# Routing each batch by itself in a decoder layer with a mixture of experts

## The chip, the cores and the metric

The kernel runs on one core of a Trainium2 chip. The metric is device time in microseconds (us) of one execution. Three runs of the kernel before took 1116.57, 1119.63 and 1120.16 us; the median is 1119.63.

## The reference

One decoder layer over x (4 batches x 512 tokens x 256) with a context of 4 x 1024 x 256: causal self-attention, cross-attention, and a mixture of 8 experts, each followed by a residual sum and a layer norm.

```python
x = layernorm(x + attn(x, x, x, sa_..., causal=True), ln1_g, ln1_b)        # 16 heads of 16
x = layernorm(x + attn(x, ctx, ctx, ca_..., causal=False), ln2_g, ln2_b)
x = layernorm(x + moe(x), ln3_g, ln3_b)

def moe(x):                                   # 2048 tokens, D = 256, FF = 1024, E = 8, K = 2
    topw, topi = top_k(softmax(x @ rw + rb), 2);  topw = softmax(topw)
    h  = gelu(x @ w1[e] + b1[e])              # erf form, for each expert e
    eo = h @ w2[e] + b2[e]
    return sum over the token's two experts of topw * eo
```

With the inputs that the reference draws, the first three batches send 613 rows to expert 0 and 538 to expert 1; all four send 794 and 726.

## The kernel before

**Attention.** A unit of work is four heads of one batch, self or cross (B = 4 batches, 4 units each, `UNIT_LIST`). Self-attention of batch b + 2 is interleaved with cross-attention of batch b. For each unit the kernel forms the row maxima (`max`: TensorE multiplies, VectorE reduces, L999 and L1200; GpSimd splits the maxima in parts, L879; SyncE puts them into the query stack, L775), then the scores transposed, with the maximum subtracted (`score`, L1026, ScalarE's Exp, L1143) and the weighing of the values (`weigh`, L1041). After a batch's last unit come transposes (`att_turn`), the output projection and the residual (`out`, L1063, L1233), the layer norm (`stats`, `norm`) and, behind cross-attention, the router (`route`, L1095, L1319).

**The order** of all these steps is one list, `ORDER`. A planner (`Planner`, L91) writes it from estimated costs: at each point it takes, of several tracks, the step that can start soonest by its books, with ranks for ties. All engines go through this one list, each taking its own part of every step, so each engine's program is in a fixed order; TensorE holds two result slots for VectorE (`VS = 2`) and three for ScalarE (`AS = 3`). A few steps are put in by hand after the planning (L175 to L187).

**Routing.** `Routing.choose` (L684) takes the two best experts of each token on VectorE (`max`, `max_index`, one-hot sums), TensorE ranks the rows of each expert by two products with triangles and ones (`rank`, L698, L699), and `Routing.place` (L701) turns that into row numbers in `slots_dram`, where each expert has a stretch of `CAP` rows. Each step on VectorE waits for the one before it. GpSimd then scatters tile by tile and choice by choice (128 rows each) with indirect DMAs. Before, batches 0 to 2 (12 tiles) are chosen and placed together after batch 2's router, and their 24 scatters are put behind the following weighings, two at a time (L175 to L181); batch 3's four tiles are done at the end (`place_last`, L1479) with 8 scatters more.

**Early tiles.** Experts 0 and 1 start on rows of the first three batches ahead of the rest: up to `EARLY_TILES = 4` tiles of 128 rows each. Here both have four. Once all 24 scatters and the padding stores have landed, SyncE loads the tiles one after the other (L793, with two more behind them), then b1 and b2 (L798, L799). An expert's tile: VectorE copies the row tile and its transpose (`copy_row`, `copy_column`), TensorE multiplies by w1 (L1436, eight parts) while ScalarE applies Gelu with b1 (L1450), TensorE transposes the next row tile (L1426) and multiplies by w2 (L1444), VectorE adds b2 (L1476), GpSimd scatters the result to tokens (L807). Around batch 3's end the order is: `out`, `stats`, `norm`, all four tiles of expert 0, then transposes and router of batch 3, its choosing, ranking and placing, then all four tiles of expert 1. Gelu's table is loaded by a warm-up (L1163) that waits for b1 and b2; TensorE's first tile waits for that warm-up (`gelu_done`). The last norm multiplies by gamma and adds beta on VectorE (L1252 to L1260); all other norms do so on GpSimd.

**Main tiles.** Then the other 28 tiles run over all eight experts (L1594), and the weighted sum of each token's two results with the last norm ends the kernel. At the hand-over VectorE waits for the last early token store (L1646) before it copies the first main rows.

## Time and profile before

| | |
|---|---|
| median of three runs | 1119.63 us |
| the profiled execution | 1118.63 us |
| its span (first to last instruction) | 1116.9 us |
| TensorE busy | 1022.3 us (92%) |
| ScalarE, VectorE, GpSimd busy | 589.3, 563.2, 306.8 us |
| attention, about | 15 to 782 us of the span |
| early tiles, about | 795 to 865 us |
| main tiles, about | 871 to 1076 us |

The profile is of one execution. PE is TensorE (PEld its weight loads), DVE VectorE, ACT ScalarE, POOL GpSimd, SP SyncE; L12 is line 12 of the kernel. Busy times are of arithmetic; waiting and issuing are not counted. In the view in order of time a line has the start, the duration, the engine, the line, the operation, output <- inputs, and in brackets how long the engine had been idle and what ended that.

### The profile page before, as it was taken

The page shows a single profiled execution, that of the slowest core. Times are in us where ns is not written, and L with a number is a line of the kernel's source. Part 1 is how long each engine was busy: PE and PEld are TensorE (multiplying, and loading weights), DVE is VectorE, ACT ScalarE, POOL GpSimd, SP SyncE. Part 2 cuts the span into 40 slices and gives each one's busy share as a digit, 9 for nine tenths or more (in the row PEclk, how much of TensorE's full clock was granted, in tenths as well). Part 3 has the DMA queues.
Part 4 walks back from the last instruction along what each step waited for, and adds up shares of the span by engine and source line. Part 5 has one row for each costly group of instructions (what it writes and reads, how often), then busy time and mean ns, then how long its engine had stood idle before and what let it go on. Part 6 is the DMA issues. An engine that isn't in the chain of part 4 may idle for free.

```text
span 1116.9 us, 19112 instructions
## 1 busy us (share of the span) xinstructions
PE 1022.3 (92%) x6320; PEld 593.2 (53%) x6321; DVE 563.2 (50%) x922; ACT 589.3 (53%) x1200; POOL 306.8 (27%) x416
## 2 busy tenths in 40 slices
PE   2999899999999999999999999998589899999976
PEld 1644445334345544344433343323578799999965
DVE  2452567776655767765786765750332121221226
ACT  1365354676765576666566656665223344333462
POOL 5634632404103622102243021251013111111114
PEclk9999999999999999999999999998789899999988
DMA  7544132003104201102602011022103053125134
GB/s 203 148 124 113 58 96 77 20 2 100 44 1 124 76 2 41 46 3 68 207 2 77 10 44 42 10 87 62 58 19 109 15 193 116 42 98 184 45 94 147
DMA packets 71649, 83.98 MB, mean 75 GB/s; under 512 B 10656, under 2 KB 65184, under 8 KB 71456
## 3 DMA queue, kind: packets, MB, share of 16 engines
q1 hardware_dynamic: 66080, 65.79, 20.5%
q0 software_dynamic: 5504, 17.34, 4.6%
q8 instruction: 38, 0.62, 0.2%
q14 instruction: 27, 0.22, 0.1%
HBM read 38.89 MB, written 12.36 MB: 46 GB/s over the span
## 4 chain that ended last, share of the span: by engine, by line
PE 78%; DVE 6%; ACT 5%; DMA 3%; issue 2%; POOL 2%; SPq 2%; ACTq 0%; POOLq 0%; DVEq 0%
PE o_bank L1041 14%; PE v_slot L1444 11%; PE a_bank L1026 10%; PE a_bank L1436 9%; PE v_slot L999 9%; PE a_bank L969 6%; PE a_bank L982 4%; DVE max_q L1200 4%; ACT probs L1143 3%; PE v_slot L1003 3%; PE o_bank L1436 3%; PE v_slot L1063 2%; DMA inputs<-slots_in 2%; PE v_slot L1049 1%; PE v_slot L1004 1%
## 5 line engine op out<-in xcount | busy, mean ns | idle before, releaser
L1200 DVE TENSOR_REDUCE max_q<-v_slot 128x1 f32<-128x1024 f32 (+3 forms) x352 | 398.6, 1172 | 143.0 <-PE v_slot L999 90.0
L1143 ACT ACTIVATE probs<-a_bank 128x512 f32<-128x512 f32 (+1 forms) x688 | 361.9, 591 | 178.5 <-PE a_bank L1026 117.5
L1026 PE MATMUL a_bank<-q_stack_cross,k_stack_cross 99*128 99x512 bf16 x512 | 165.6, 383 | 5.8 <-ACT probs L1143 4.0
L1450 ACT ACTIVATE hidden<-a_bank,b 128x128 f32<-128x128 f32 x216 | 79.4, 368 | 158.7 <-PE a_bank L1436 145.0
L999 PE MATMUL v_slot<-k_stack_cross,q_stack_cross 96*128 96x512 bf16 x512 | 152.0, 383 | 4.1 <-DVE max_q L1200 2.9
L1041 PE MATMUL o_bank<-probs,v_cross 128*32 128x512 f32 x1024 | 137.9, 611 | 6.0 <-ACT probs L1143 3.2
L1444 PE MATMUL v_slot<-stack_or_weights,hidden 128*128 128x256 f32 x576 | 130.3, 379 | 0.0
L1436 PE MATMUL a_bank<-x_col,stack_or_weights 128*128 128x128 f32 x864 | 113.1, 282 | 16.2 <-ACTq L1164 13.5
L1026 PEld LDWEIGHTS a_bank<-q_stack_cross,k_stack_cross 99*128 99x128 bf16 x512 | 46.5, 97 | 137.2 <-ACT probs L1143 89.4
L1436 PEld LDWEIGHTS a_bank<-x_col,stack_or_weights 128*128 128x128 f32 x864 | 109.3, 199 | 18.8 <-ACTq L1164 13.9
L1444 PEld LDWEIGHTS v_slot<-stack_or_weights,hidden 128*128 128x128 f32 x576 | 106.6, 190 | 13.0
L879 POOL CAST max_p<-max_q 128x16 bf16<-128x16 f32 x32 | 6.3, 198 | 299.9 <-DVE max_q L1200 299.8
L999 PEld LDWEIGHTS v_slot<-k_stack_cross,q_stack_cross 96*128 96x128 bf16 x512 | 42.3, 98 | 84.4 <-DVE max_q L1200 36.3
L1455 DVE COPY x_col<-v_slot 128x256 f32<-128x256 f32 x38 | 16.1, 425 | 123.6 <-PE v_slot L1426 123.6
L1570 POOL DMA_INDIRECT token_out<-y_row,to_i x28 | 26.9, 959 | 184.5 <-DVE y_row L1476 184.5
L865 POOL TENSOR_TENSOR rest<-rest,parts 128x512 f32<-128x512 f32 x40 | 46.2, 1154 | 100.0 <-ACT parts L1123 99.7
L1003 PE MATMUL v_slot<-stack_or_weights 96*128 96x128 bf16 (+3 forms) x256 | 60.1, 307 | 5.0 <-DVE max_q L1200 3.3
L1026 PE MATMUL a_bank<-stack_or_weights 99*128 99x512 bf16 (+3 forms) x256 | 64.2, 307 | 0.5 <-ACT probs L1143 0.2
L1004 PE MATMUL v_slot<-mask_q,ident_b 128*128 128x128 bf16 x256 | 49.1, 222 | 0.0
L1029 PE MATMUL a_bank<-mask_k,ident_b 128*128 128x128 bf16 x256 | 49.1, 221 | 0.0
L1041 PEld LDWEIGHTS o_bank<-probs,v_cross 128*32 128x32 f32 x1024 | 20.4, 108 | 52.3 <-ACT probs L1143 39.6
L1041 PE MATMUL o_bank<-probs,v_self 128*32 128x128 f32 (+3 forms) x512 | 46.5, 443 | 0.8 <-ACT probs L1143 0.7
(236 smaller groups left out, 1154.2 us busy)
## 6 DMA issues: line engine op xcount, KB each, us to landing
stack_or_weights<-in_e_w SPq DMA_DIRECT2D x16, 1024.0 KB, 7.9
stack_or_weights<-parts SPq DMA_DIRECT2D x96, 128.0 KB, 2.4
k_stack_cross<-parts SPq DMA_DIRECT2D x96, 128.0 KB, 2.4
q_stack_cross<-parts SPq DMA_DIRECT2D x48, 128.0 KB, 2.4
inputs<-in_ctxT POOLq DMA_DIRECT2D x4, 1024.0 KB, 8.8
y_got<-token_out SPq DMA_DIRECT2D x16, 256.0 KB, 6.1
x_slots<-slots_in SPq DMA_DIRECT2D x30, 129.0 KB, 2.1
inputs<-in_xT POOLq DMA_DIRECT2D x4, 512.0 KB, 4.7
```

The lines of the kernel that those rows point to most:

```text
L969: last = nc.tensor.matmul(bank[:, :], w[wname][:, kk, ch * P:(ch + 1) * P], src[:, kk, t0:t0 + S], start=(kk == 0), stop=(kk == DC - 1))
L999: last = nc.tensor.matmul(slot[:, half * S:(half + 1) * S], lhs, k_stack[1][0:KR, G * u + j, half * S:(half + 1) * S], start=True, stop=True)
L1003: nc.tensor.matmul(slot[:, at:at + keys], lhs, k_stack[0][0:KR, G * u + j, 0:keys], start=True, stop=False)
L1004: last = nc.tensor.matmul(slot[:, at + keys - P:at + keys], ident_b[:, :], mask_q[:, :], start=False, stop=True)
L1026: last = nc.tensor.matmul(bank[:, i * cols:(i + 1) * cols], lhs, q_stack[kind][0:KM, G * u + j, q0:S], start=True, stop=bool(kind))
L1029: last = nc.tensor.matmul(bank[:, i * cols:i * cols + P], ident_b[:, :], mask_k[:, :], start=False, stop=True)
L1041: last = nc.tensor.matmul(o_bank[32 * j:32 * (j + 1), q0:S], v_ext[kind][:, kt, G * u + j, :], probs[NO.tile[n, kt] % 2][:, j, q0:S], star ...
L1143: nc.scalar.activation(probs[tile % 2][:, js[0]:js[-1] + 1, q0:S], a_bank[at % AS][:, 0:len(js) * (S - q0)].rearrange("p (j t) -> p j t", ...
L1200: nc.vector.tensor_reduce(most, rows, X, ALU.max, negate=True).then_inc(v_free, 1)
L1436: last = nc.tensor.matmul(h_bank[f % HB][:, 0:P], w1[i][:, c, f * P:(f + 1) * P], x_col[:, c, :], start=(c == 0), stop=(c == DC - 1))
L1444: last = nc.tensor.matmul(y_bank[:, 0:D], hidden[:, f, :], w2[i][:, f, :], start=(f == 0), stop=(f == FC - 1))
L1450: nc.scalar.activation(hidden[:, f, :], h_bank[f % HB][:, 0:P], ACT.Gelu, bias=b1[:, bass.ds(e * FC + f, 1)]).then_inc(flow.gelu_done, 1)
```

## The change

Each of the batches 0 to 2 is chosen, ranked and placed directly after its own router, and its 8 scatters are put behind the following weighings one at a time. The planner's costs for `choose` and `place` go from 5000 and 3000 to 2400 and 2200 ns. The fields of `Routing` lie in a space of their own (some share it), and `place` of a later batch waits for the scatters of those before. The early tiles of experts 0 and 1 are counted by whole tiles of rows (at least two) and run in parts: part 0 is all of expert 0's but the last, between batch 3's norm and its router; part 1 is that last one, behind the router, whose choosing VectorE does at once; then ranking; parts 2 and 3 are expert 1's, with VectorE's counting of main tiles after its first. The last norm's gamma and beta go to GpSimd. b1 is loaded with the constants at the start, and the warm-up waits for it alone; VectorE's finish waits for b2. The padding rows share the memory of `y_self` and are made after batch 2's choosing; each early expert gets two padding stores instead of one. SyncE's late padding waits for the ends of the experts' rows (`ends_ready`) rather than for the counts. At the hand-over to the main tiles VectorE copies the first rows before it waits for the last early store.

```diff
-    early = 2 * LAST_BATCH + 4
-    return early if part == 1 else chosen(1) + placed(1) + 1 + 2 * QT + 4
+CHOICE, PLACING = 2 * QT + 4, 9
+def chosen(b):
+    return b * (CHOICE + PLACING) + CHOICE + (b == B - 1)
...
-            if b == B - 2:
-                c_chain += [("choose",), ("place",)]
+            if b < B - 1:
+                c_chain += [("choose", b), ("place", b)]
...
-            started = started or ev == ("place",)
-            if started and ev[0] == "weigh" and rows:
-                spread += [rows.pop(0), rows.pop(0)]
+            if ev[0] == "place":
+                rows += [("scatter", ev[1] * QT + t, k) for t in range(QT) for k in range(2)]
+            if ev[0] == "weigh" and rows:
+                spread.append(rows.pop(0))
...
-        for step, behind in ((("first_row",), ("att_turn", B - 1, 1)), (("experts", 0), ("norm", B - 1, 1)), (("rank",), ("route", B - 1)), (("experts", 1), ("rank",))):
+        for step, behind in ((("pads",), ("choose", B - 2)), (("first_row",), ("att_turn", B - 1, 1)), (("experts", 0), ("norm", B - 1, 1)), (("experts", 1), ("route", B - 1)),
+                             (("rank",), ("experts", 1)), (("experts", 2), ("rank",))):
...
-            d[ev] = self.use("dve", ready, 5000)
+            d[ev] = self.use("dve", ready, 2400)
         elif k == "place":
-            self.v_job(200, 3000, ready)
+            self.v_job(200, 2200, ready)
...
+            sp.dma_start(b1[:, :], a["e_b1"]).then_inc(b1_in, 16)
             sp.dma_start(router_b[:, :], a["router_b"].rearrange("(o n) -> o n", o=1).to_broadcast([P, E])).then_inc(const_in, 16)
...
-                sp.dma_start(slots_dram[bass.ds(end, P), :], pad_rows[:, :]).then_inc(early_pads_out, 16)
+                for i in range(EARLY_LEAST):
+                    sp.dma_start(slots_dram[bass.ds(end + i * P, P), :], pad_rows).then_inc(early_pads_out, 16)
...
-            sp.dma_start(b1[:, :], a["e_b1"]).then_inc(moe_const, 16)
             sp.dma_start(b2[:, :, :], a["e_b2"].rearrange("(o e) n -> o e n", o=1).to_broadcast([P, E, D])).then_inc(moe_const, 16)
...
-                elif k == "norm" and not on_vector(*ev[1:]):
+                elif k == "norm":
...
-                    if t == 0 and kk == 0:
-                        pool.wait_ge(slots_ready, 2)
-                        pool.wait_ge(kept, NO.ln[B - 2, 1] + 1)
+                    b = t // QT
+                    if t % QT == 0 and kk == 0:
+                        pool.wait_ge(slots_ready, 2 * (b + 1))
+                        pool.wait_ge(kept, NO.ln[b, 1] + 1)
...
-                        pe.wait_ge(early.gelu_done, pe.value_load(early_tiles_i[0:1, 0:1], min_val=1, max_val=EARLY_TILES) * FC + HB)
+                        pe.wait_ge(early.gelu_done, early_head(pe) * FC + HB)
...
                 elif k == "place":
+                    b = ev[1]
                     slot = v_next(ev)
-                    pe.wait_ge(route, chosen(1))
-                    first_rows.rank(slot).then_inc(v_full, 1)
+                    pe.wait_ge(route, chosen(b))
+                    batch_rows[b].rank(slot).then_inc(v_full, 1)
...
                         sc.wait_ge(early_ready, 1)
-                        sc.wait_ge(moe_const, 32)
+                        sc.wait_ge(b1_in, 16)
                         nc.scalar.activation(gelu_warm[:, :], b1[:, 0:1], ACT.Gelu).then_inc(warmed, 1)
...
-                    if on_vector(b, kind):
...
-                        nc.vector.tensor_tensor(yk[:, :, :], yk[:, :, :], gam, ALU.mult).then_inc(scaled, 1)
...
+                    if b:
+                        dve.wait_ge(scattered, 16 * 2 * QT * b)
+                    last = batch_rows[b].place(route_step, v_slot[NO.v[ev] % VS])
...
-                    align_step(nc.vector.tensor_scalar(early_f[:, :], early_f[:, :], float(P - 1), None, ALU.add))
...
-                        dve.wait_ge(moe_const, 32)
+                        dve.wait_ge(moe_const, 16)
                         dve.wait_ge(v_free, NO.v["out", B - 1, 1] + 1)
                         dve.sem_inc(early.y_evac, 1)
-                    expert_tiles(dve, early, e, lambda g, i: finish_tile(dve, early, e, g))
+                    if part < 2:
+                        early_part(dve, part, lambda g: finish_tile(dve, early, expert_of(part), g))
+                    else:
+                        finish_tile(dve, early, 1, first_of_second(dve))
+                        count_tiles(dve)
+                        early_part(dve, 3, lambda g: finish_tile(dve, early, 1, g))
...
+                    if b == B - 1:
+                        choose_last(dve)
...
+        def early_part(eng, part, body):
+            if part == 0:
+                with eng.Fori(0, early_head(eng)) as i:
+                    body(nc.s_assert_within(eng.snap(i), 0, EARLY_TILES - 2, ...))
+            elif part == 1:
+                body(nc.s_assert_within(eng.snap(early_head(eng)), EARLY_LEAST - 1, EARLY_TILES - 1, ...))
+            else:
+                first = eng.value_load(early_first_i[0:1, 1:2], min_val=EARLY_LEAST, max_val=EARLY_TILES)
+                with eng.Fori(part - 2, early_tiles(eng, 1)) as i:
+                    body(nc.s_assert_within(eng.snap(first + i), EARLY_LEAST, EARLY * EARLY_TILES - 1, ...))
...
+            dve.wait_ge(early.y_evac, count + 1)
+            dve.sem_inc(main.y_evac, 1)
             dve.wait_ge(early.row_ready, count + 2)
-            dve.wait_ge(early.y_evac, count + 1)
-            dve.wait_ge(early.y_stored, count * 16)
-            dve.sem_inc(main.y_evac, 1)
             copy_row(dve, main, 0)
             copy_column(dve, main, 0)
             copy_row(dve, main, 1)
+            dve.wait_ge(early.y_stored, count * 16)
+            dve.sem_inc(passed, 1)
```

## Rows read from the trace of the kernel before

**Rows 1.** Stretches (us): length, busy PE, PEld, DVE, ACT, POOL (instructions); clock, DMA, GB/s.

```profile
380.00:420.00 40.00, 39.58 (x278) 16.17 (x276) 28.14 (x40) 28.90 (x56) 13.14 (x15) 1.00 0.05 15
705.00:742.00 37.00, 34.51 (x181) 10.67 (x180) 29.87 (x89) 21.58 (x42) 11.14 (x17) 0.91 0.11 37
742.00:772.00 30.00, 24.37 (x135) 5.35 (x133) 1.01 (x4) 22.72 (x44) 13.83 (x16) 1.00 0.25 85
772.00:834.00 62.00, 42.88 (x257) 38.90 (x257) 17.81 (x67) 15.84 (x39) 5.25 (x6) 0.81 0.13 41
```

**Rows 2.** The chain of waits that ended last: start, us, what; from 759 us.

```profile
759.06 2.53 DMA slots_in<-x_all,xres
...
787.56 2.15 DMA inputs<-slots_in
790.18 4.81 DMA b<-in_e_b
...
801.41 3.46 PE v_slot L1444 x16
```

**Rows 3.** In order of time, around the output projection and the first early tiles.

```profile
776.72 4.97 PE L1063 MATMUL v_slot<-w_ca_wo,o_t 128*128 128x256 f32 x16 [0.35 <-ACT o_t L1107]
...
786.37 1.38 DVE L1250 TENSOR_SCALAR y_cross<-y_cross,mv,rstd 128x256 f32<-128x256 f32 x4 [1.49 <-POOL rstd L895]
...
795.05 1.28 ACT L1163 ACT_TABLE_LOAD   x1 [18.39 <-DMA b<-in_e_b]
...
804.70 1.50 PE L1436 MATMUL a_bank<-x_col,stack_or_weights 128*128 128x128 f32 x12
...
811.95 1.50 PE L1436 MATMUL a_bank<-x_col,stack_or_weights 128*128 128x128 f32 x12
```

**Rows 4.** In order of time, around the last batch's router and expert 1's first tile.

```profile
826.44 1.04 PE L951 MATMUL a_bank<-ident,y_cross 128*128 128x128 f32 x8
...
828.21 1.95 PE L1095 MATMUL v_slot<-w_router,o_t 128*128 128x8 f32 x16 [0.74 <-ACT o_t L1107]
...
832.02 0.19 DVE L692 TENSOR_TENSOR route_late<-route_late 128x32 bf16<-128x32 f32 x1
...
833.88 2.92 PE L1436 MATMUL a_bank<-x_col,stack_or_weights 128*128 128x128 f32 x12 [1.37 <-issue]
...
834.51 0.16 DVE L717 CAST route_late<-route_late 128x8 uint32<-128x8 f32 x1
...
842.85 1.50 PE L1436 MATMUL a_bank<-x_col,stack_or_weights 128*128 128x128 f32 x12
```

**Rows 5.** In order of time, VectorE between the early and the main tiles.

```profile
864.78 0.42 DVE L1476 TENSOR_TENSOR y_row<-v_slot,b 128x256 f32<-128x256 f32 x1 [2.04 <-PE v_slot L1444]
...
868.62 0.29 DVE L1461 COPY x_row<-x_slots 128x256 f32<-128x256 f32 x1 [3.41 <-DMA token_out<-y_row,to_i]
```

**Rows 6.** In order of time, GpSimd's eleventh scatter and SyncE's early padding stores.

```profile
742.57 1.01 POOL L915 DMA_INDIRECT slots_in<-x_all,xres  x1 [0.15 <-issue]
...
745.27 1.52 SPq L787 DMA_DIRECT2D slots_in<-pad_rows  x2
```

**Rows 7.** In order of time, where the last constant lands at the start.

```profile
25.83 2.35 POOL L889 TENSOR_TENSOR xres<-xres,out_b 128x1024 f32<-128x1024 f32 x1 [9.96 <-DMA router_b<-in_router_b]
25.86 2.36 DVE L1271 CAST x_all<-token_i 128x16 f32<-128x16 int32 x1
...
25.89 4.61 PE L982 MATMUL a_bank<-w_ca_wv,inputs 128*128 128x256 f32 x10 [5.85 <-DMA router_b<-in_router_b]
```

**Rows 8.** In order of time, GpSimd's norm of batch 2, first and last addition of four.

```profile
386.44 2.35 POOL L902 TENSOR_TENSOR y_self<-y_self,ln_gb 128x1024 f32<-128x1024 f32 x1 [2.53 <-DVE y_self L1250]
...
393.63 2.36 POOL L889 TENSOR_TENSOR xres<-xres,out_b 128x1024 f32<-128x1024 f32 x1
```

**Rows 9.** In order of time, the routing of batches 0 to 2, first and last steps.

```profile
711.06 0.92 DVE L687 MAX8 top_val<-logits 128x8 f32<-128x8 f32 x12
...
722.16 0.17 DVE L717 CAST xres<-xres 128x24 uint32<-128x24 f32 x1
```

More of the change, by code:

```diff
@@ L42 @@
 EARLY_TILES = 4
+EARLY_LEAST = 2
 ROWS_LAND = 5300
[L46 to L52 removed]
+CHOICE, PLACING = 2 * QT + 4, 9
+def chosen(b):
+    return b * (CHOICE + PLACING) + CHOICE + (b == B - 1)
 UNIT_LIST = [(b, 0, u) for b in range(2) for u in range(UNITS)]
@@ L717, in place @@
                 return vec.tensor_copy(self.slot_i, self.slot_f)
-        first_rows = Routing(xres[:, :, :].rearrange("p q d -> p (q d)"), 0, LAST_BATCH)
+        batch_rows = [Routing(route_space, b * QT, (b + 1) * QT) for b in range(B)]
         def route_at(b):
             return 512 if b == B - 1 else 0
-        def on_vector(b, kind):
-            return b == B - 1 and kind == 1
         CASTS = 8
@@ L1276, in attention_vector @@
                 elif k == "choose":
-                    dve.wait_ge(v_free, NO.v["route", B - 2] + 1)
-                    first_rows.choose(route_step)
-                    assert routed[0] == chosen(1)
+                    b = ev[1]
+                    dve.wait_ge(v_free, NO.v["route", b] + 1)
+                    batch_rows[b].choose(route_step)
+                    assert routed[0] == chosen(b)
                 elif k == "place":
+                    b = ev[1]
                     dve.wait_ge(v_full, NO.v[ev] + 1)
-                    last = first_rows.place(route_step, v_slot[NO.v[ev] % VS])
+                    if b:
+                        dve.wait_ge(scattered, 16 * 2 * QT * b)
+                    last = batch_rows[b].place(route_step, v_slot[NO.v[ev] % VS])
                     last.then_inc(v_free, 1)
@@ L1333, in decoder_layer @@
         to_i = sb("to_i", [P, 1], U32)
-        late = Routing(sb("route_late", [P, QT * D]), TT - QT, TT)
         tiles_i = sb("tiles_i", [P, E], I32)
@@ L1410, in expert_tiles, with early_tiles, first_of_second, early_head @@
             return first + count
-        def early_count(eng):
-            return (eng.value_load(early_first_i[0:1, 1:2], min_val=1, max_val=EARLY_TILES)
-                    + eng.value_load(early_tiles_i[0:1, 1:2], min_val=1, max_val=EARLY_TILES))
+        def early_tiles(eng, e):
+            return eng.value_load(early_tiles_i[0:1, e:e + 1], min_val=EARLY_LEAST, max_val=EARLY_TILES)
+        def first_of_second(eng):
+            return nc.s_assert_within(eng.snap(eng.value_load(early_first_i[0:1, 1:2], min_val=EARLY_LEAST, max_val=EARLY_TILES)), EARLY_LEAST, EARLY_TILES,
+                                      skip_runtime_bounds_check_because="the first expert has at most EARLY_TILES")
+        def early_count(eng):
+            return eng.value_load(early_first_i[0:1, 1:2], min_val=EARLY_LEAST, max_val=EARLY_TILES) + early_tiles(eng, 1)
+        def early_head(eng):
+            return eng.value_load(early_first_i[0:1, 2:3], min_val=EARLY_LEAST - 1, max_val=EARLY_TILES - 1)
+        def expert_of(part):
+            return 0 if part < 2 else 1
+        def early_part(eng, part, body):
+            if part == 0:
+                with eng.Fori(0, early_head(eng)) as i:
+                    body(nc.s_assert_within(eng.snap(i), 0, EARLY_TILES - 2, skip_runtime_bounds_check_because="it has at most EARLY_TILES"))
+            elif part == 1:
+                body(nc.s_assert_within(eng.snap(early_head(eng)), EARLY_LEAST - 1, EARLY_TILES - 1,
+                                        skip_runtime_bounds_check_because="it has at most EARLY_TILES"))
+            else:
+                first = eng.value_load(early_first_i[0:1, 1:2], min_val=EARLY_LEAST, max_val=EARLY_TILES)
+                with eng.Fori(part - 2, early_tiles(eng, 1)) as i:
+                    body(nc.s_assert_within(eng.snap(first + i), EARLY_LEAST, EARLY * EARLY_TILES - 1,
+                                            skip_runtime_bounds_check_because="each of the first experts has at most EARLY_TILES"))
         def load_tile(sp, flow, g, row):
```

126 lines of the change are left out of this document (64 added, 62 removed).

## The prediction

> **What bounds the kernel now.** I read the busy time by stretch first, then the chain of waits that ended last, then the instructions in order of time wherever that chain leaves TensorE. In the attention TensorE is the bound: between 380 and 420 us it is busy 39.58 of 40 us, with VectorE at 28.14. The reader is to see that this stops where the change lies: 34.51 of 37 us from 705 to 742, 24.37 of 30 from 742 to 772, and 42.88 of 62 from 772 to 834, there at a granted clock of 0.81 [rows 1].
>
> The chain names what is waited for in that last stretch. The last scatter of routed rows is issued at 759.06 and lands 2.53 later, at 761.59; ten row loads in a file follow, the last landing at 787.56 + 2.15 = 789.71; then come b1 and b2, landing at 790.18 + 4.81 = 794.99. Only then does the first early tile run [rows 2]. In order of time: the output projection ends at 776.72 + 4.97 = 781.69, ScalarE's Gelu table load waits for the biases until 795.05, and TensorE stands still in between. From the second tile on it is TensorE's own cycle, 811.95 - 804.70 = 7.25 us a tile [rows 3]. Three smaller holes follow. Routing: the transposes start at 826.44, the router ends at 830.16, and the next tile starts only at 833.88, with VectorE's choosing (to 832.21), TensorE's ranking and 1.37 us of issue between. That tile then takes 842.85 - 833.88 = 8.97 instead of 7.25, its first twelve matmuls 2.92 instead of 1.50: after the idle time TensorE is at the lower of its two clocks, 1.2 GHz [rows 3, 4]. Last, at the hand-over to the main tiles VectorE waits 3.41 us for a token store to land [rows 5].
>
> **The change part by part.** Times are of the profiled execution, 1118.63 us around a span of 1116.9, which is 1.0 below the median of the three runs (1119.63) and inside their range.
>
> *First tile.* ScalarE no longer waits for b1, so table load and warm-up (1.28 us and a little) lie behind the output projection. b2, which VectorE's finish still waits for, follows the row loads. Eight scatters of batch 2 are left where 24 stood. Fourteen were issued from 742.57 to 759.06, 16.49 / 13 = 1.27 us apart [rows 2, 6]; ten came before. One scatter for each weighing instead of two leaves about five before the same point and three after it: last issue 742.57 + 2 x 1.27 = 745.1, landed about 748. The padding then sets the start: four stores instead of two, at 1.52 / 2 each from 745.27 [rows 6], last issued about 747.6, landed about 751 by the scatter's 2.53. That is 11 us before 761.59. So the loads end near 779, and b2 alone (4.81) lands near 784. What is late next is the layer norm: VectorE's scaling ends at 786.37 + 1.38 = 787.75 [rows 3], and only behind it does VectorE release the first tile's result bank, at about 788.1. TensorE needs that for the second half of the tile, sixteen matmuls at 3.46 [rows 2]; the first half is 7.25 - 3.46 = 3.8 and fits from 781.69 if it starts by 784.3. I take 4.5 for the second half, between 3.46 and the 4.97 that the output projection's sixteen matmuls of the same size took with part of them at the lower clock. Second tile at 792.6 instead of 804.70: **12.1 gained**. Bounds: 787.8 + 3.5 gives 13.4; a loop start of 1.37, a first half at one and a half times 3.8 and a second half at twice 3.46 end at 795.7, which gives 9.0.
>
> *Gamma and beta on GpSimd.* GpSimd's additions of that size take 2.35 [rows 7], so two end near 787.8 + 4.8 = 792.6 and a copy follows. The transposes that need them come after three tiles, 792.6 + 2 x 7.25 = 807.1: cost 0, cover 14 us. Without that cover the cost would be 4.8 less VectorE's own time.
>
> *Three parts.* From second to fifth tile the kernel takes 842.85 - 804.70 = 38.15. Afterwards: two tiles (14.5), transposes and router (830.16 - 826.44 = 3.7), a loop start (0.7, between 0 and the 1.37 of rows 4), the fourth tile with choosing beside it (7.25, plus 1.0 for the clock; bounds 0 and 8.97 - 7.25), ranking and the next loop start (0.9; 0.25 to 1.6), the fifth tile at full clock (7.25). That is 35.3: **2.85 gained**, bounds 0.7 and 5.2. VectorE's counting steps lie in its wait for the fifth tile's matmuls. Behind the ranking on GpSimd's queue stand the eight late scatters (10.2 us) and the fifth tile's store; the before case has the same order, and one tile of 7.25 covers it.
>
> *Hand-over.* VectorE copies the first main rows before it waits for the store. Of 868.62 - 865.20 = 3.4 its register loads take an unknown part; I take 1.0, bounds 0 and twice 1.37: **2.4 gained**, 0.7 to 3.4.
>
> *Start.* b1's load is put ahead of the last constant, whose landing ends TensorE's 5.85 us of idleness at 25.89 [rows 7]. One more issue on SyncE: **0.5 lost**, bounds 0 and 1. The padding constants that leave GpSimd's start cost nothing there, since GpSimd waits for the same constant (9.96).
>
> *Attention.* Batches 0 and 1 get a choice and a placement of their own on VectorE, a rank on TensorE and eight scatters on GpSimd. For one batch the rows of the last one give 832.21 - 830.16 = 2.05 for choosing and about 2.1 for placing, until 834.67 [rows 4]; a rank is two small matmuls, 2/16 of the router's 1.95, 0.25. TensorE's program is in a fixed order: behind its wait for the choice, and behind a result slot that VectorE holds while it places, stand maxima, scores and weighings. GpSimd's first scatter waits for the placement with the splits and the maxima's parts queued behind it; a batch's eight take 10.2 us there, spread over eight weighings. VectorE has 12 us free in 40 [rows 1], so I take 2.3 lost for batch 0 and 1.0 for batch 1, with 0.25 as the near end. The far end is all of VectorE's time plus a lock. The row for that: at 25.86 a VectorE cast of 16 numbers took 2.36 us, exactly beside a GpSimd addition of 2.35, where the cast at 834.51 took 0.16 [rows 4, 7]. In batch 0 the new steps fall where GpSimd works without a break on another batch's norm, from 386.44 to 395.99 [rows 8], so up to 9.5 more. The Trainium skill, "SBUF — State Buffer", section "SBUF: two separate sides", says that GpSimd and such VectorE operations exclude each other on a shared port for a whole instruction; that cast agrees, and by this rule the added routing, small steps with two SBUF inputs, is dearer than its own time.
>
> For batch 2 the routing shrinks from 12 tiles to 4: from 711.06 to 722.33 it took 11.3 with waits and two maxima between [rows 9], against 4.5 for one batch [rows 4]. VectorE is busy 29.87 of 37 us there, but TensorE 34.51 [rows 1]: **1.5 gained**, bounds 0 and 4.
>
> Sum: 12.1 + 2.85 + 2.4 - 0.5 - 2.3 - 1.0 + 1.5 = 15.05; 1118.6 - 15.05 = **1103.6 us**.
>
> **The rivals.** *Late rows* (0.10): GpSimd still has the scatters behind the maxima's parts, the loads start as late as now, and b2 lands at 794.6. The first tile's second half then ends at 799 instead of 792.6, 6.3 lost: 1110. For it: one queue holds both kinds; against it: 16 of 24 scatters are gone by then. This is also the case in which the change doesn't do what it says.
> *The lock, by half* (0.12): batches 0 and 1 each cost up to 2.05 + 2.1 + 9.5 = 13.7; half of the two reaches TensorE, 13.7, and batch 2 gains nothing: 1118.6 - 17.35 + 0.5 + 13.7 = 1115.5. For it: the cast of rows 7 and TensorE's full stretch in rows 1; against it: VectorE's free 12 us.
> *Slower* (0.06): the same place, with nothing hidden, since TensorE's fixed order passes every delay on: 27.4 + 0.5 - 17.35 gives 1129. It decides from the point where over 16.9 of the 27.4 reach TensorE.
> *All covers hold* (0.10): the near ends together, 13.4 + 5.2 + 3.4 + 4 - 0.5 = 25.5: 1093.
>
> **How the numbers follow.** The forecast has 0.62, from 1097 to 1110 by the bounds of the first tile and of the routing. The range 1094 to 1114 adds the late rows, most of the good end and the lower third of the lock: about 0.84. About 0.3% (3.4 us) is what a measurement of this kernel can tell from no change. Faster: 0.62 + 0.10 + 0.10 + 0.07 of the lock = 0.89; within: the other 0.05; slower: 0.06.
>
> **What would show it.** Right: the Gelu table load directly behind ScalarE's copies for the output projection; the first early tile within 2 us of the projection's end and a wait inside it for VectorE; row loads starting near 752 and ending near 779; less than 1.5 us between router and next tile; about 4 us between the last early result and the first main tile, where 6 stood. Wrong: the loads' start unmoved, the table load waiting for a DMA again, VectorE steps of choice or placement in batches 0 and 1 that take over 1 us each beside GpSimd, or TensorE idle at a rank there.

## The result and the profile after

The changed kernel takes **1129.89 us** (median of 8 runs, 1128.97 to 1132.57) where the kernel before takes 1118.7 (8 runs, 1116.57 to 1120.16): a ratio of 1.0103, 95% interval 1.0091 to 1.0115. It is slower by some 11 us, where 15 us less was forecast; the interval is clear of 1. The profiled execution spans 1129.4 us against 1116.9.

I laid the two traces side by side at points that both have: the cross projections of batches 0 and 1, the end of the last one, the second and sixth early tiles, and the first main tile. A plus is time gained. The last column is the first experiment, below. The two measured columns are of one execution each.

| stretch | forecast | changed kernel | order restored |
|---|---|---|---|
| start to batch 0's cross projection (356.04 before, 356.14 after) | -0.5 | -0.1 | +0.9 |
| from there to batch 1's (189.57, 194.96) | -2.3 | -5.4 | -5.2 |
| from there to the end of the last projection (236.08, 262.79) | -1.0 + 1.5 | **-26.7** | +6.3 |
| to the second early tile (23.01, 8.86) | +12.1 | +14.1 | +14.6 |
| second to sixth early tile (38.15, 32.78) | +2.85 | +5.4 | +5.4 |
| sixth early to first main tile (28.16, 26.46) | +2.4 | +1.7 | +1.7 |
| main tiles to the end (245.9, 247.4) | 0 | -1.5 | -2.8 |
| sum | +15.05 | -12.5 | +20.9 |

The tail, where the change was meant to pay, gives what was forecast and more in this execution. One stretch of the attention costs 26.7 us. Busy times by stretch (length, then busy PE, PEld, DVE, ACT, POOL with their instructions, granted clock, DMA share, GB/s), first of the changed kernel:

```profile
380.00:420.00 40.00, 36.44 (x251) 15.26 (x250) 32.63 (x64) 25.05 (x48) 21.16 (x23) 0.96 0.13 40
660.00:712.00 52.00, 46.41 (x239) 13.22 (x239) 9.10 (x10) 39.41 (x76) 6.57 (x10) 1.00 0.11 31
712.00:748.00 36.00, 26.27 (x87) 12.59 (x88) 24.20 (x33) 3.17 (x6) 11.26 (x15) 0.66 0.08 22
```

and of the kernel before, for the two stretches that [rows 1] do not have:

```profile
660.00:712.00 52.00, 49.77 (x272) 20.30 (x270) 33.09 (x55) 33.75 (x63) 17.39 (x22) 0.99 0.17 47
712.00:748.00 36.00, 32.51 (x163) 8.21 (x159) 25.64 (x71) 22.00 (x43) 14.86 (x19) 0.92 0.16 57
```

The first row answers to the first of [rows 1] and is the smaller matter. In the second VectorE, busy 33 of 52 us before, now does 9: ten instructions. Afterwards it is ScalarE that stands still (3.17 of 36), TensorE is busy 26.27 of 36, and at a clock of 0.66, a mix of its two levels. The two engines that should work beside each other work one after the other. In order of time, VectorE of the changed kernel:

```profile
667.76 2.35 DVE L1216 TENSOR_REDUCE max_q<-v_slot 128x1 f32<-128x1024 f32 x2 [0.93 <-PE v_slot L1014]
...
674.15 0.21 DVE L1223 COPY max_t<-v_slot 48x128 bf16<-48x128 bf16 x1 [3.07 <-PE v_slot L1025]
717.86 1.22 DVE L1249 TENSOR_TENSOR y_cross<-v_slot,x_all 128x1024 f32<-128x1024 f32 x1 [43.50 <-PE v_slot L1078]
720.85 1.23 DVE L1216 TENSOR_REDUCE max_q<-v_slot 128x1 f32<-128x1024 f32 x1 [1.77 <-PE v_slot L1014]
```

The maxima of unit 29 end at 670; those of unit 30 begin at 720.85, and VectorE is idle for 43.50 us between. It waits for no transfer and no lock, but for TensorE, which is busy with something else. What TensorE does late shows in its rows, those of the kernel before first:

```profile
667.56 1.88 PE L969 MATMUL a_bank<-o_t,w_ca_wq 128*128 128x512 f32 x4
...
678.15 1.04 PE L951 MATMUL a_bank<-ident,y_cross 128*128 128x128 f32 x8
682.52 3.62 PE L1063 MATMUL v_slot<-w_ca_wo,o_t 128*128 128x256 f32 x16
```

and of the changed kernel:

```profile
709.07 1.88 PE L984 MATMUL a_bank<-o_t,w_ca_wq 128*128 128x512 f32 x4
711.88 1.09 PE L966 MATMUL a_bank<-ident,y_cross 128*128 128x128 f32 x8
714.03 3.72 PE L1078 MATMUL v_slot<-w_ca_wo,o_t 128*128 128x256 f32 x16 [1.06 <-ACT o_t L1123]
```

The first is `split(3,9)`, the product that makes the last queries of batch 3, 1.88 us long. Unit 30's maxima need it. It stands at 667.56 before and at 709.07 after, although ScalarE has written its input, the transposed first norm of batch 3, by 591.83.

**Why it moved.** `ORDER` is written by the planner, and the change altered two of its costs and added the choosing and placing of batches 0 and 1 to it. I laid the two orders side by side: they agree up to the choosing of batch 0, then differ by a few places, and of the 1523 events that both have (scatters, choosing, placing and padding left aside) the one that moved furthest is split(3,9), 74 places later; behind it come unit 30's maxima and `att_turn(2,1)`. Of the steps that could start within 60 ns of the soonest, these lines of the planner's `rank` pick one (a lower rank goes first; `act` and `dve` are how far ScalarE and VectorE are booked ahead):

```python
        if name == "main":                       # scores
            return 3 + act / 1e4
        return 2 if min(act, dve) > 600 else 5   # steps of the batch chains: splits, projections, router
```

A chain step goes ahead of scores only while both engines are booked for over 600 ns. When VectorE's maxima run out, because the next ones still lack a chain step, VectorE's book is empty, the chain steps get rank 5, and all scores of units 28 and 29 go first. The step that would give VectorE work is put off because VectorE has none. I worked the planner's books out again for both kernels: split(3,9) stood at 667.3 and now stands at 707.9; the books' end goes from 792.9 to 822.8. It was close before, too: when split(3,9) was taken there, VectorE was booked for 737 ns, against the 600 of the rule.

The tail of the changed kernel, in order of time, answers to [rows 3] and [rows 4]:

```profile
810.14 1.28 ACT L1179 ACT_TABLE_LOAD   x1
810.17 3.72 PE L1078 MATMUL v_slot<-w_ca_wo,o_t 128*128 128x256 f32 x16 [0.70 <-ACT o_t L1123]
813.73 1.50 PE L1482 MATMUL a_bank<-x_col,stack_or_weights 128*128 128x128 f32 x12
...
819.19 3.72 PE L1490 MATMUL v_slot<-stack_or_weights,hidden 128*128 128x256 f32 x16 [1.51 <-DVEq L1326]
822.75 1.50 PE L1482 MATMUL a_bank<-x_col,stack_or_weights 128*128 128x128 f32 x12
...
839.01 1.95 PE L1111 MATMUL v_slot<-w_router,o_t 128*128 128x8 f32 x16 [0.74 <-ACT o_t L1123]
840.82 1.58 PE L1482 MATMUL a_bank<-x_col,stack_or_weights 128*128 128x128 f32 x12
```

The table load lies beside the projection, the first tile starts as that ends, its second half waits 1.51 us, and the tile behind the router starts at once and at full clock.

### The profile page after: what moved, and what is told of

Read it like the earlier page. It is cut to its first block, busy times and chain, and to the rows that moved or that the text cites. A ratio compares the mean times of both kernels' runs of the same rounds, so it can differ in the third digit from the quotient of the medians.

```text
span 1129.4 us, 19159 instructions
## 1 busy us (share of the span) xinstructions
PE 1034.5 (92%) x6324; PEld 592.8 (52%) x6325; DVE 572.4 (51%) x949; ACT 588.8 (52%) x1200; POOL 312.9 (28%) x419
## 4 chain that ended last, share of the span: by engine, by line
PE 75%; DVE 8%; ACT 5%; DMA 5%; SPq 3%; issue 2%; POOL 1%; DVEq 0%; ACTq 0%; POOLq 0%
PE o_bank L1056 13%; PE v_slot L1490 11%; PE a_bank L1041 10%; PE v_slot L1014 9%; PE a_bank L1482 8%; PE a_bank L984 6%; DVE max_q L1216 4%; ACT probs L1159 4%; PE a_bank L997 4%; PE v_slot L1018 3%; PE o_bank L1482 3%; PE v_slot L1078 2%; DMA inputs<-slots_in 2%; PE v_slot L1019 1%; PE v_slot L1064 1%
## 5 line engine op out<-in xcount | busy, mean ns | idle before, releaser
L1014 PE MATMUL v_slot<-k_stack_cross,q_stack_cross 96*128 96x512 bf16 x512 | 159.2, 399 | 13.6 <-DVE max_q L1216 9.6
L1482 PE MATMUL a_bank<-x_col,stack_or_weights 128*128 128x128 f32 x864 | 110.6, 279 | 1.8 <-issue 1.8
L1482 PEld LDWEIGHTS a_bank<-x_col,stack_or_weights 128*128 128x128 f32 x864 | 107.0, 195 | 3.7 <-issue 2.0
```

What stands on the lines that cost most here:

```text
L1014: last = nc.tensor.matmul(slot[:, half * S:(half + 1) * S], lhs, k_stack[1][0:KR, G * u + j, half * S:(half + 1) * S], start=True, stop=True)
L1482: last = nc.tensor.matmul(h_bank[f % HB][:, 0:P], w1[i][:, c, f * P:(f + 1) * P], x_col[:, c, :], start=(c == 0), stop=(c == DC - 1))
```

## The experiments

Theory A is the order. Theory B was the nearest to my prediction's rivals: the added routing on VectorE and GpSimd's lock take time that TensorE's fixed order passes on. My rival "Slower" gave 1129 for that, which is the time measured, so the time alone could not tell them apart.

**1. Take split(3,9) first.** One rule more in the planner, the same instructions.

```diff
+        if ev == ("split", B - 1, 9):
+            return 0.6
         if name in ("turn",):
```

> The changed kernel with one rule more in the planner: the restacking of the last q_cross (split 9 of batch 3) is taken as soon as it can be. No instruction is added or taken away; three batches still route and scatter by themselves, GpSimd still does the last gamma and beta. Theory A (the 32 us that attention lost lie in the static order: split(3,9) stood behind all scores of units 28 and 29, unit 30's maxima could not start): the last output projection ends at 783 to 789 instead of 813.9, the gap of 43.5 us on VectorE ahead of unit 30's maxima is gone, the gains of the tail stay, 1099 to 1106 us. Theory B (the routing steps of batches 0 to 2 and GpSimd's port lock take VectorE's time in a fixed order, which no order of split(3,9) gives back): over 1122 us, the projection's end after 808.

Measured: 1098.11 us, ratio to the kernel before 0.9826 (0.9796 to 0.9857). The last projection ends at 776.01 + 3.72 = 779.73, and VectorE's gap ahead of unit 30's maxima is 6.59 us. Time and end came out a little below what was expected for theory A (1099 and 783). Theory B falls: the added steps are all still in this kernel. Its column in the table is the change without the accident, but for the +6.3: run 9 shows that some 5 us of it come without the new routing, and go with a lower clock in the kernel before's profiled execution.

**2. Change one number of the books.** `place` is put down at 1500 ns, everything else as in the changed kernel; nothing that runs is different but its order.

```diff
-            self.v_job(200, 2200, ready)
+            self.v_job(200, 1500, ready)
```

> The changed kernel with one number of the planner's books changed: the cost that it puts down for a batch's placing is 1500 ns instead of 2200. All instructions are the same, only their order may change. Theory A (the order tips on a rule with a threshold, so that any small shift of the books can tip it back): split(3,9) comes back before the last scores of unit 28, 1099 to 1107 us, within 5 us of the run in which split(3,9) is taken first. Theory B (the routing's own time and the lock): no change, 1126 to 1133 us.

Measured: 1101.19 us, ratio 0.984 (0.9809 to 0.9871). An entry that is 700 ns off in the books moves the kernel by 29 us.

**3. Do the same to the kernel before.**

```diff
-        return 2 if min(act, dve) > 600 else 5
+        return 2 if min(act, dve) > 750 else 5
```

> The kernel before with one number of the planner changed: a step of the batch chains may be taken ahead of scores when ScalarE and VectorE have over 750 ns of work in the books, instead of 600. The routing is the old one, in one piece behind batch 2. Theory A: here too split(3,9) is put behind the scores of units 28 and 29 (in the planner's books 43 us later), and the kernel before loses what the changed one lost, 25 to 35 us: 1143 to 1153 us. Theory B (the loss comes from the split routing and the lock, which this kernel does not have): within 4 us of the kernel before, 1115 to 1123 us.

Measured: 1151.09 us, ratio 1.0301 (1.0273 to 1.033), 32 us slower than the kernel before beside it (1119.17), with the old routing and nothing of the change. The 737 ns in VectorE's book now miss the rule. Its trace has the same hole, on VectorE:

```profile
672.59 0.22 DVE L1207 COPY max_t<-v_slot 48x128 bf16<-48x128 bf16 x1 [0.81 <-PE v_slot L1010]
716.31 1.22 DVE L1233 TENSOR_TENSOR y_cross<-v_slot,x_all 128x1024 f32<-128x1024 f32 x1 [43.51 <-PE v_slot L1063]
```

43.51 us here and 43.50 in the changed kernel. The cause needs nothing of the change except that it shifted the books.

**4. Is it that one step, or the rule?** split(3,9) early, but at rank 2.

```diff
+        if ev == ("split", B - 1, 9):
+            return 2
         if name in ("turn",):
```

> As the run with split(3,9) taken first, but at the planner's rank for chain steps when the engines have work (2) instead of ahead of everything. In the books split(3,9) then comes at 658.8 us, as early as there (658.4), but another step that unit 30's maxima need as well, split(3,7), falls behind the scores of units 28 and 29 (to 708). Theory A1 (the rule itself starves: whatever chain step unit 30's maxima still lack gets the last rank once VectorE's book is empty, and that book is empty because those maxima cannot start): 1124 to 1136 us, with a gap of 35 us or more on VectorE between the maxima of units 29 and 30. Theory A2 (the loss is the lateness of split(3,9) alone): 1097 to 1107 us.

Measured: 1131.55 us (two runs), ratio 1.0126 (1.0104 to 1.0149). VectorE of this run:

```profile
674.48 0.22 DVE L1225 COPY max_t<-v_slot 48x128 bf16<-48x128 bf16 x1 [3.10 <-PE v_slot L1027]
718.57 1.22 DVE L1251 TENSOR_TENSOR y_cross<-v_slot,x_all 128x1024 f32<-128x1024 f32 x1 [43.87 <-PE v_slot L1080]
```

With split(3,9) early the hole is as long, since another split that the same maxima need, split(3,7), is now the starved one (at 708 in the books). It is the rule: my first wording, "split(3,9) is late", named the victim.

**5. Mend the rule.** A chain step also goes first when the next maxima cannot start for want of one.

```diff
+        m, i = self.tracks["max"], self.at_head["max"]
+        blocked = i < len(m) and self.needs(m[i]) is None
-        return 2 if min(act, dve) > 600 else 5
+        return 2 if min(act, dve) > 600 or blocked else 5
```

> The changed kernel with the planner's rule mended instead of one step being moved: a chain step is also taken at rank 2 when the next maxima cannot start yet for want of it, whatever the engines' books say. In the books the attention ends 5.6 us later than in the run with split(3,9) first (798.1 against 792.5) and 24.7 earlier than in the changed kernel. Theory A: 1100 to 1108 us, no gap of over 15 us on VectorE before unit 30's maxima. Theory B (routing time and lock): over 1122 us.

Measured: 1104.65 us, ratio 0.9891 (0.987 to 0.9912). VectorE's gap ahead of unit 30's maxima is 10.66 us. The kernel is 6.5 us behind run 1, where its books said 5.6; but in its trace only 4.3 of that are order (batch 0's cross projection starts at 359.45 instead of 355.17), and 2.8 are a tile at a lower clock (see run 7). In the books, worked out for 88 pairs of costs (`choose` 1200 to 5000, `place` 1000 to 3000 ns), the mended rule ends between 796 and 802 us for every pair. The old rule ends between 792 and 825, and over 820 for 31 of the 88.

**6. The lock, by itself.** What is left of theory B is the 5.2 to 5.4 us of batch 0. These are rows of the changed kernel, GpSimd's norm of batch 2 and VectorE's steps of choosing and placing batch 0, then the same three steps of batch 1:

```profile
386.54 2.35 POOL L915 TENSOR_TENSOR y_self<-y_self,ln_gb 128x1024 f32<-128x1024 f32 x1 [2.53 <-DVE y_self L1266]
387.49 1.44 DVE L699 CAST route_space<-route_space 128x8 f32<-128x8 uint32 x1
388.97 2.42 POOL L917 TENSOR_TENSOR y_self<-y_self,ln_gb 128x1024 f32<-128x1024 f32 x1
389.22 2.22 DVE L702 TENSOR_TENSOR route_space<-route_space 128x32 bf16<-128x32 f32 x1
...
393.78 2.36 POOL L902 TENSOR_TENSOR xres<-xres,out_b 128x1024 f32<-128x1024 f32 x1
393.99 2.23 DVE L717 TENSOR_TENSOR_SCAN route_space<-route_space 128x32 f32<-128x32 f32 x1
...
591.25 0.17 DVE L699 CAST route_space<-route_space 128x8 f32<-128x8 uint32 x1
591.72 0.19 DVE L702 TENSOR_TENSOR route_space<-route_space 128x32 bf16<-128x32 f32 x1
594.46 0.23 DVE L717 TENSOR_TENSOR_SCAN route_space<-route_space 128x32 f32<-128x32 f32 x1
```

Each of the three ends within 0.1 us of the GpSimd addition beside it (388.93 and 388.89, 391.44 and 391.39, 396.22 and 396.14): 1.27 + 2.03 + 2.00 = 5.3 us more than batch 1's. The edit, on top of run 1, plans the choosing of batch 0 behind the transposes of that norm:

```diff
         if k == "choose":
-            return d["route", ev[1]]
+            return d["route", ev[1]] if ev[1] else d.get(("norm_turn", 2, 0))
```

> The run with split(3,9) first, with batch 0's choosing and placing planned behind the transposes of batch 2's first norm, about 9 us later, when GpSimd has done that norm. In the changed kernel three VectorE steps of batch 0 took 1.45, 2.2 and 2.2 us beside GpSimd's norm where the same steps of batch 1 take 0.17, 0.19 and 0.23; the stretch between the cross output projections of batches 0 and 1 is 194.8 to 195.0 us there and was 189.6 before. Theory L (the lock makes batch 0's cost): the three steps take 0.17 to 0.23 each, the stretch shrinks to 190 to 192.5 us, 1094 to 1097 us. Theory F (the cost is the routing's own steps in a fixed order, wherever they stand): the stretch stays at 194 to 196, 1097 to 1100 us.

Measured: 1095.55 us, ratio 0.981 (0.9792 to 0.9829). In order of time:

```profile
356.17 3.67 PE L1080 MATMUL v_slot<-w_ca_wo,o_t 128*128 128x256 f32 x16
...
397.69 0.17 DVE L701 CAST route_space<-route_space 128x8 f32<-128x8 uint32 x1
...
398.16 0.19 DVE L704 TENSOR_TENSOR route_space<-route_space 128x32 bf16<-128x32 f32 x1
...
400.89 0.22 DVE L719 TENSOR_TENSOR_SCAN route_space<-route_space 128x32 f32<-128x32 f32 x1
...
547.50 3.62 PE L1080 MATMUL v_slot<-w_ca_wo,o_t 128*128 128x256 f32 x16
```

The stretch between the two projections is 191.33 us, where the changed kernel and seven of these runs, with the steps beside the norm, had 194.73 to 195.41 and the kernel before 189.57. So of batch 0's 5.2 us the steps held beside GpSimd made about 3.4; the other 1.8 are left to the routing's own steps and their place in the order (1.0 against run 9's stretch of 190.35). The 3.4 are not VectorE's time alone. TensorE of the changed kernel stands still ahead of batch 0's rank:

```profile
392.76 0.21 PE L708 MATMUL v_slot<-route_space,before_b 128*128 128x32 bf16 x1 [2.38 <-DVE max_q L1216]
```

and its granted clock from 392 to 398 is 0.72, where run 6 and the kernel before have 1.00. In the whole time the difference to run 1 is inside the intervals; the stretch in the trace is what shows it. Its median is the lowest of the study.

The last four runs test the terms of the tail.

**7. Ranking back ahead of the covering tile** (on top of run 1).

```diff
-(("experts", 1), ("route", B - 1)), (("rank",), ("experts", 1)), (("experts", 2), ("rank",))
+(("rank",), ("route", B - 1)), (("experts", 1), ("rank",)), (("experts", 2), ("experts", 1))
```

> The run with split(3,9) first, with batch 3's ranking put back directly behind its router, ahead of the early tile that the change placed between them (all else stays). Theory C (that tile covers VectorE's choosing, and without it TensorE idles and takes the next tile at the lower clock): TensorE waits 1.5 to 3 us between the router and the next tile, that tile's first twelve matmuls take over 2 us instead of 1.58, and the kernel is 2 to 5.5 us slower than that run, 1100 to 1104 us. Theory O (the wait is absorbed by the slack of the tiles behind it): within 1.5 us of it.

Measured: 1102.2 us, ratio 0.9863 (0.9843 to 0.9882), 4 us behind run 1. TensorE:

```profile
807.16 1.95 PE L1113 MATMUL v_slot<-w_router,o_t 128*128 128x8 f32 x16 [0.74 <-ACT o_t L1125]
811.35 0.21 PE L710 MATMUL v_slot<-route_space,before_b 128*128 128x32 bf16 x1 [2.23 <-DVE route_space L704]
...
812.19 2.93 PE L1484 MATMUL a_bank<-x_col,stack_or_weights 128*128 128x128 f32 x12 [0.61 <-issue]
...
822.24 1.50 PE L1484 MATMUL a_bank<-x_col,stack_or_weights 128*128 128x128 f32 x12
```

Some 3 us are waiting (809.11 to 812.19), and the tile behind takes 822.24 - 812.19 = 10.05 instead of run 1's 7.38, at a granted clock of 0.56 from 812.2 to 818.7. That the wait lowered the clock is not shown here. Run 5 has the covering tile, and its TensorE waits no longer than run 1's:

```profile
808.74 2.38 PE L1113 MATMUL v_slot<-w_router,o_t 128*128 128x8 f32 x16 [0.74 <-ACT o_t L1125]
810.97 2.91 PE L1484 MATMUL a_bank<-x_col,stack_or_weights 128*128 128x128 f32 x12
...
821.18 1.58 PE L1484 MATMUL a_bank<-x_col,stack_or_weights 128*128 128x128 f32 x12
```

That tile took 10.21 us, at a clock of 0.51 from 811 to 817, and in run 2 it took 9.01; in the changed kernel and runs 1, 4, 6, 8 and 10 it took 7.38. The profiled execution of run 7 was also the slowest of its five (1105.16; the others 1101.47 to 1102.73), so the 3 us of waiting account for most of the 4.

**8. Gamma and beta back on VectorE** (on top of run 1). The last norm's branch on GpSimd is left out and VectorE does the three operations of the kernel before, before it releases the first tile's result bank.

```diff
-                elif k == "norm":
+                elif k == "norm" and ev[1:] != (B - 1, 1):
...
+                    if (b, kind) == (B - 1, 1):
...
+                        nc.vector.tensor_tensor(yk[:, :, :], yk[:, :, :], gam, ALU.mult).then_inc(scaled, 1)
...
+                        nc.vector.tensor_tensor(yk[:, :, :], yk[:, :, :], bet, ALU.add).then_inc(y_ready, 1)
...
+                        nc.vector.tensor_copy(dst, yk[:, :, :]).then_inc(kept, 1)
```

> The run with split(3,9) first, with the last norm's gamma and beta (and the copy of the rows) back on VectorE. Theory N (that part pays in the first early tile: VectorE releases the tile's result bank only behind the norm, so three operations of 1.23, 1.23 and 0.69 us are on the path): the second half of the first tile starts 3 to 4.5 us later, 1101 to 1103 us, while the x_row copy and the to_i step of the first tile, 2.32 and 1.93 us beside GpSimd, fall back to 0.3 and 0.2. Theory O (it is worth nothing by itself, TensorE waits for other things there): within 1 us of 1098.

Measured: 1105.79 us, ratio 0.9901 (0.9885 to 0.9918): theory N, but dearer than its 3 to 4.5. TensorE's second half of the first tile, and the granted clock of that stretch:

```profile
787.94 6.27 PE L1501 MATMUL v_slot<-stack_or_weights,hidden 128*128 128x256 f32 x16 [5.02 <-DVEq L1337]
794.05 1.50 PE L1493 MATMUL a_bank<-x_col,stack_or_weights 128*128 128x128 f32 x12
```

```profile
788.00:794.00 6.00, 6.00 (x16) 4.83 (x17) 1.45 (x5) 0.00 (x0) 0.00 (x0) 0.57 0.00 0
```

In run 1 the same wait is 1.08 and the same sixteen matmuls take 3.72. The wait grows by 3.9, and behind it the matmuls run near the lower level, 1.2 GHz, for 2.55 more. From the first tile to the second it is 15.09 us instead of 8.59.

**9. b1 early, alone, in the kernel before.** To make room the padding rows lie in `y_self`, as in the change.

```diff
+            sp.dma_start(b1[:, :], a["e_b1"]).then_inc(b1_in, 16)
             sp.dma_start(router_b[:, :], ...)
...
-                        sc.wait_ge(moe_const, 32)
+                        sc.wait_ge(b1_in, 16)
```

> The kernel before with one part of the change alone: b1 is loaded with the constants at the start and the Gelu warm-up waits for it only (to make room, the padding rows lie in y_self and are made later, as in the change). Routing, scatters, norm, tiles and order of work stay. Theory P (the prediction's working of the first tile): the table load lies behind the projection, the first half of the first tile too, the second half waits for b2 at about 794.6 and the second tile starts near 798.1 instead of 804.7: 5 to 7 us faster, 1111 to 1114 us. Theory Q (b1 is hidden anyway, since b2 and the row loads land just as late): within 2 us of the kernel before.

Measured: 1113.12 us, ratio 0.9954 (0.9938 to 0.9971), inside the expected 1111 to 1114. TensorE's second half of the first tile and the second tile:

```profile
792.91 5.72 PE L1448 MATMUL v_slot<-stack_or_weights,hidden 128*128 128x256 f32 x16 [11.55 <-DVEq L1317]
798.47 1.50 PE L1440 MATMUL a_bank<-x_col,stack_or_weights 128*128 128x128 f32 x12
```

The second tile starts at 798.47 instead of 804.70; 798.1 was expected, but by another split: b2 was there 1.7 us earlier than I put it, and the sixteen matmuls behind the 11.55 us of waiting took 5.72, not 3.46. Those 1.7 are hardly the edit's: the row loads start at 761.32 instead of 763.16, behind an attention whose granted clock was 1.00 from 705 to 742, where the kernel before's execution had 0.91 [rows 1]. Without that 1.84 the second tile gains 4.4, and the medians differ by 4.8 (1117.94 beside this run). So b1 alone is worth some 4.5 us, and the rest of the first tile's gain needs the earlier rows and the shorter norm.

The same execution gives a second reading. From batch 1's cross projection to the end of the last one it takes 230.83 us, with the old routing and the old order, where the kernel before's took 236.08; the last projection takes 3.72 instead of 4.97. So 5.25 of the +6.3 in the table come without the new routing and without a new order.

**10. The hand-over as it was** (on top of run 1): VectorE's wait for the last early store goes back ahead of its first main rows.

```diff
+            dve.wait_ge(early.y_stored, count * 16)
+            dve.sem_inc(passed, 1)
             copy_row(dve, main, 0)
             copy_column(dve, main, 0)
             copy_row(dve, main, 1)
-            dve.wait_ge(early.y_stored, count * 16)
-            dve.sem_inc(passed, 1)
```

> The run with split(3,9) first, with the hand-over as it was: VectorE waits for the last early token store before it copies the first main rows. Theory H (the prediction's 2.4 us, bounds 0.7 and 3.4): from the last early result to the first main tile 5.3 to 7.9 us instead of 4.5, 1099 to 1101.5 us. Theory O (the loop start and the register loads take that time anyway): within 0.7 us in the trace, 1097 to 1099 us.

Measured: 1100.59 us, ratio 0.9852 (0.9829 to 0.9875). Run 10, VectorE and TensorE:

```profile
844.32 0.42 DVE L1524 TENSOR_TENSOR y_row<-v_slot,b 128x256 f32<-128x256 f32 x1 [2.18 <-PE v_slot L1492]
848.18 0.29 DVE L1509 COPY x_row<-x_slots 128x256 f32<-128x256 f32 x1 [3.43 <-DMA token_out<-y_row,to_i]
...
850.55 2.92 PE L1484 MATMUL a_bank<-x_col,stack_or_weights 128*128 128x128 f32 x12 [1.33 <-DVE x_col L1503]
```

and run 1:

```profile
842.88 0.42 DVE L1524 TENSOR_TENSOR y_row<-v_slot,b 128x256 f32<-128x256 f32 x1 [2.17 <-PE v_slot L1492]
844.73 0.42 DVE L1509 COPY x_row<-x_slots 128x256 f32<-128x256 f32 x1 [1.42 <-issue]
...
847.42 2.92 PE L1484 MATMUL a_bank<-x_col,stack_or_weights 128*128 128x128 f32 x12 [1.68 <-issue]
```

From the end of the result to the first main tile it is 850.55 - 844.74 = 5.81 (before too, 871.01 - 865.20) against 847.42 - 843.30 = 4.12: 1.7 gained, inside theory H's bounds.

## Why the prediction was wrong

**The step that failed is *Attention*.** It said "TensorE's program is in a fixed order" and priced only what the added steps could delay within it. The order is fixed while the kernel runs; it is not fixed between two kernels whose planner gets other costs and other events. The text ahead of the prediction tells both that the planner's costs go from 5000 and 3000 to 2400 and 2200 and that its ranks decide, and the sum has no term for it, no rival, and no bound. The stretch with the missing term measured -26.7 us where +0.5 stood; runs 1, 2 and 5 take it away without touching what is computed, and runs 3 and 4 make it again.

**The rival "Slower" had the time and not the cause.** It put 1129 on VectorE's routing and the lock, up to 27.4 us. Batch 0 lost 5.4, about 3.4 of it by the lock (run 6); batch 1's steps took their usual times, and the stretch in which they lie is 1.05 shorter in run 1 (229.78) than in run 9 with the old routing. What would have told the two apart was in the prediction's last part: VectorE steps of over 1 us, or TensorE idle at a rank, in batches 0 *and* 1. Both were there in batch 0 (2.38 us of idleness at its rank); in batch 1 the steps were short, and the 43.50 us hole is on neither list.

**Batch 0's term was too small**, 2.3 for 5.2 to 5.4. Batch 1's 1.0 lost can't be told apart from batch 2's 1.5 gained. Together they were to give 0.5; against the kernel before's trace run 1 gives 6.3, but against run 9's it gives 1.05, and runs 2, 5, 6, 7, 8 and 10, which have no hole either, give -0.8 to 1.1 (229.71 to 231.62). So these two terms are not contradicted. The lock of the far end was real for batch 0, if not at its full price, where [rows 8] showed GpSimd's four additions without a break just where the new steps would fall; I took the value between the ends, although the nearest row, the cast of [rows 7], spoke for the lock. The Trainium skill, "SBUF — State Buffer", section "SBUF: two separate sides", fits these rows also in what it exempts: it names VectorE operations with two SBUF inputs or in the modes that use both ports, and the maxima, which read PSUM, keep their 1.2 us each beside the same additions (two in 2.36 us from 391.48 in the changed kernel, beside the addition that starts at 391.47).

**First tile: right mechanism, size 2 too small.** 14.1 and 14.6 were measured for 12.1 (bounds 9.0 to 13.4), as its text described it: table load behind the copies, first half at once, a wait inside (1.51 in the changed kernel, 1.08 in run 1). I had let VectorE's release of the result bank wait until the scaling ends. In run 1 TensorE goes on at 784.61, while the scaling, which starts at 784.41, is still running, and the next tile starts 3.55 later, where I had 4.5. The rows came as forecast once the order was right: loads from 749.81 (forecast 752). Gamma and beta on GpSimd were put at cost 0, which is right; what the part saves was hidden in this term, and run 8 puts it at 6.5.

**Three parts: too small in most runs.** 5.4 for 2.85, just over the bound of 5.2. I had left a loop start of 0.7 behind the router and 1.0 for the clock; TensorE goes on at 840.82 without any pause and the tile takes 7.38. In runs 2 and 5, where that tile was at a lower clock, the gain was 3.7 and 2.1 (34.41 and 36.03 for 38.15). What lowered the clock there is open.

**Hand-over** 1.7 for 2.4, inside its bounds. **Main tiles** were taken as unchanged; they lose 1.5 to 2.8. In run 1 TensorE waits 0.6 for a main row that now comes later (VectorE waits 5.97 us for it, 5.01 before), and the rest was not followed up.

With the order restored the sum of the prediction, 1103.6, stands against 1098.1 and 1101.2 (runs 1 and 2), inside its range. Some of that is luck: batch 0 cost 2.9 more than its term, first tile and three parts gave 2.5 more each, and some 5 us in the comparison of the traces go with the clock of one execution. The range failed because it was drawn around the steps of the diff and not around the list that the diff rewrites.

## What to carry to other kernels

Where the order of a kernel is computed from estimated costs, a change to a cost, or one event more, is a change to the whole order: compare the two orders first, event by event, and price the largest move before any edited step. A rule that ranks work by how busy an engine is can starve that very engine, when the step that would feed it is ranked by the same measure; let a step through that the next work of an idle engine lacks, even if that costs a little in the books. When one engine has a long hole and the engine that ends it was busy all the time, look first at what that engine did instead: here it was a matter of order, not of speed.

## What the runs showed of the hardware

**The pause has a second price.** Behind a wait of 1.08 us on TensorE sixteen matmuls of the second half took 3.72 us (granted clock 1.00, run 1), behind 5.02 us 6.27 (0.57 from 788 to 794, run 8), behind 11.55 us 5.72 (0.63 from 792.9 to 798.4, run 9). Behind the 2.38 us at batch 0's rank the clock was 0.72 from 392 to 398. The lower clock also came without such a wait: in run 5 the tile behind the router took 10.21 instead of 7.38 at 0.51, with TensorE busy but for 0.74 us just before.

**A held step ends with the operation that holds it.** VectorE's steps of 0.17 to 0.23 us came out at 1.44 to 2.23, each to within 0.1 us of the end of GpSimd's addition, while a step that began in the 0.08 us between two additions (at 388.96) took its usual 0.23. GpSimd paid little: its addition took 2.42 instead of 2.35.
